# A decoder layer's cross attention: the two heads of a pair on separate row halves of TensorE

## The edit

The first head of a pair lies on partitions 0 to 47 and the second on 64 to 111, in both `keys` and `qm`. `qm` has no zero blocks and its two memsets are gone. A score matmul takes 48 rows instead of 96; each of the four products becomes two matmuls of 48 rows and 112 columns, the first head's into one bank and the second head's into the other. The order of the heads in a bank changes with it, and the places in `weigh_rows` and `weighted` follow. A key read of 32 partitions becomes two of 16. Tiles named spare keep the memory addresses of the rest.

```diff
--- before.py
+++ after.py
@@ -66,7 +66,8 @@
 QB = ((4, 5), (7, 7))
 
 NP = H // 2
-PR = 6 * DH
+PR = 3 * DH
+ROWS = (slice(0, PR), slice(P // 2, P // 2 + PR))
 ONE = 2 * B * D + 4 * KB * T + BH * D + D + 6 * HALF + NF * D
 LOW = (KB * HH * S + KB * NK * HH * S + NP * (SK + 1) + 2 * H + H * DH + KB * S)
 PAD = 2 * B * D + 4 * KB * T - LOW
@@ -191,9 +192,11 @@
         khl = sb("khl", [P, 2, KB, SK + 1], F32R, to=two)
         cxt = (sb("cxt0", [P, KB, SK], to=two), cxt1)
         mask_in = sb("mask_in", [S, 2, SK], I32, to=two)
-        qm[0] = sb("qm0", [P, NP, 2, S], F32R, to=two)
+        qm[0] = sb("qm0", [P, NP, S], F32R, to=two)
+        sb("spare0", [P, NP, S], to=two)
         keys[0] = sb("keys0", [P, NP, SK + 1], F32R, to=two)
-        qm[1] = sb("qm1", [P, NP, 2, S], F32R, to=two)
+        qm[1] = sb("qm1", [P, NP, S], F32R, to=two)
+        sb("spare1", [P, NP, S], to=two)
         vs = sb("vs", [KT, 2, NK, H, VW], to=two)
         two.close()
 
@@ -250,7 +253,7 @@
         k_done, khi_ready, k_out, v_done, v_out = (
             sem("k_done"), sem("khi_ready"), sem("k_out"), sem("v_done"), sem("v_out"))
         mb_ready, mb_some, bv_added = sem("mb_ready"), sem("mb_some"), sem("bv_added")
-        q_written, k_written, q_zero = sem("q_written"), sem("k_written"), sem("q_zero")
+        q_written, k_written = sem("q_written"), sem("k_written")
         q_in = [sem(f"q_in{n}") for n in range(2)]
         k_in = [[sem(f"k_in{n}{k}") for k in range(KB)] for n in range(2)]
         s_done, max_ready = sem("s_done"), sem("max_ready")
@@ -405,8 +408,11 @@
                 sp.wait_ge(k_written, 16 * (KB * b + k + 1))
                 ge(sp, st_done, 6 * (b - 2) + 3 * (k + 1))
                 for block, part in enumerate((0, 1, 0)):
-                    sp.dma_start(keys[b % 2][block * 2 * DH:(block + 1) * 2 * DH, k * HG:(k + 1) * HG, :].bitcast(F32),
-                                 k_dram[b % 2, part, k].rearrange("(q r) c -> r q c", q=HG)).then_inc(k_in[b % 2][k], 16)
+                    rows_k = k_dram[b % 2, part, k].rearrange("(q i d) c -> i d q c", q=HG, i=2)
+                    for i in range(2):
+                        own = slice(i * P // 2 + block * DH, i * P // 2 + (block + 1) * DH)
+                        sp.dma_start(keys[b % 2][own, k * HG:(k + 1) * HG, :].bitcast(F32),
+                                     rows_k[i]).then_inc(k_in[b % 2][k], 16)
 
             def read_q(b):
 
@@ -415,8 +421,8 @@
                 for block, part in enumerate((0, 0, 1)):
                     q = q_dram[part].rearrange("k p t -> (k p) t").rearrange("(q i d) t -> i d q t", q=NP, i=2)
                     for i in range(2):
-                        own = slice((2 * block + i) * DH, (2 * block + i + 1) * DH)
-                        sp.dma_start(qm[b % 2][own, :, i, :].bitcast(F32), q[i][:, :, seq(b)]).then_inc(q_in[b % 2], 16)
+                        own = slice(i * P // 2 + block * DH, i * P // 2 + (block + 1) * DH)
+                        sp.dma_start(qm[b % 2][own, :, :].bitcast(F32), q[i][:, :, seq(b)]).then_inc(q_in[b % 2], 16)
 
             sp.dma_start(cxt[0][:, :, :], context[0]).then_inc(in_ctx[0], 16)
             sp.dma_start(mask_in[:, 0, :], mask[0]).then_inc(in_mask[0], 16)
@@ -436,7 +442,6 @@
             sp.wait_ge(v_done, NK)
             sp.wait_ge(mb_ready, 1)
             load_batch(2)
-            sp.wait_ge(q_zero, 2)
             write_q(0)
             read_q(0)
             sp.wait_ge(p_done, 4)
@@ -490,8 +495,6 @@
 
             begin(pool, acc_done)
             link(pool.memset(nhalf[:, :], -0.5))
-            for n in range(2):
-                pool.memset(qm[n][:, :, :, :].bitcast(F32), 0.0).then_inc(q_zero, 1)
 
             def rsqrt(ln, part, bs=None):
 
@@ -541,7 +544,7 @@
                 for i in range(2):
                     heads = slice(i * HG, (i + 1) * HG)
                     v = smaxT[:, k, :].unsqueeze(1).to_broadcast([MR, HG, S])
-                    m = rowmask[0:MR, heads].unsqueeze(2).to_broadcast([MR, HG, S])
+                    m = rowmask[0:MR, i:HH:2].unsqueeze(2).to_broadcast([MR, HG, S])
                     pool.tensor_tensor(weighed[:, k, heads, :], v, m, ALU.mult).then_inc(weighed_ready, 1)
 
             def split_context(b):
@@ -1633,10 +1636,10 @@
                     if h + i == 0:
                         pe.wait_ge(q_in[b % 2], 96 * (b // 2 + 1))
                     if (h + i) % HH == 0:
-                        pe.wait_ge(k_in[b % 2][h // HH], 48 * (b // 2 + 1))
+                        pe.wait_ge(k_in[b % 2][h // HH], 96 * (b // 2 + 1))
                         ge(pe, maxT_out, 2 * b + h // HH)
                     ge(pe, max_ready, H * b + h + i - 1)
-                    mm(bank[0:S, i, 0:SK + 1], qm[b % 2][0:PR, h // 2, i, :], keys[b % 2][0:PR, h // 2, :],
+                    mm(bank[0:S, i, 0:SK + 1], qm[b % 2][ROWS[i], h // 2, :], keys[b % 2][ROWS[i], h // 2, :],
                        start=True, stop=True).then_inc(s_done, 1)
 
             def turn_max(b, k):
@@ -1652,9 +1655,9 @@
                 ge(pe, exp_done, 6 * b + u - 1)
                 for n in range(HG):
                     p = k * HG + n
-                    mm(bank[0:KT, 2 + 2 * (u % 2) + n // 2, n % 2 * 2 * S:(n % 2 + 1) * 2 * S],
-                       keys[b % 2][0:PR, p, t * KT:(t + 1) * KT],
-                       qm[b % 2][0:PR, p, :, :].rearrange("p i t -> p (i t)"), start=n % 2 == 0, stop=False)
+                    for i, r in enumerate(ROWS):
+                        mm(bank[0:KT, 2 + 2 * (u % 2) + i, n * S:(n + 1) * S],
+                           keys[b % 2][r, p, t * KT:(t + 1) * KT], qm[b % 2][r, p, :], start=n == 0, stop=False)
 
             def biases(b, u):
 
@@ -1678,8 +1681,9 @@
                 for t in range(NK):
                     for c in range(HG):
                         j = i * HG + c
+                        place = j % 2 * HG + j // 2
                         ins = mm(bank[32 * c:32 * c + VW, 6, g * S:(g + 1) * S], vs[:, b % 2, t, k * HH + j, :],
-                                 prob[:, k, t, j * S:(j + 1) * S], start=t == 0, stop=t == NK - 1)
+                                 prob[:, k, t, place * S:(place + 1) * S], start=t == 0, stop=t == NK - 1)
                 if i == 1:
                     ins.then_inc(pv_done, 1)
```

## The computation

```python
# x: 8 x 112 x 256, ctx: 8 x 375 x 256, 16 heads of 16, all fp32
def xattn(q, k, v, mask, ...):
    qh = head_split(q @ Wq.T + bq)          # 8 x 16 x 112 x 16
    kh = head_split(k @ Wk.T + bk)          # 8 x 16 x 375 x 16
    vh = head_split(v @ Wv.T + bv)
    scores = einsum('bhqd,bhkd->bhqk', qh, kh) / sqrt(16)
    scores = where(mask == 0, -inf, scores)
    probs = softmax(scores)
    return einsum('bhqk,bhkd->bhqd', probs, vh)

x = x + attn(layernorm(x))
x = x + xattn(layernorm(x), ctx, ctx, mask)
x = x + ffn(layernorm(x))                   # 8 experts, router and gating weights
```

## Baseline

| what | value |
| --- | --- |
| time, median of 3 runs | 746.52 us |
| time of the profiled execution | 743.28 us |
| its span, first to last instruction | 741.5 us |
| mean granted clock of TensorE | 0.986 |
| TensorE matmuls busy | 700.4 us (94%), 4092 instructions |
| VectorE busy | 449.4 us (61%) |
| ScalarE busy | 308.9 us (42%) |
| GpSimd busy | 371.7 us (50%) |
| chain of waits, TensorE's share | 75% |
| same, score matmuls (L1639) | 2% |
| same, products (L1655) | 2% |
| DMA | 41717 packets, 60.81 MB |

### Its profile

One profiled execution on the slowest core, in us unless ns is written; L12 is line 12 of the kernel. 1 busy time (PEld: TensorE's weight loads), 2 busy tenths in 40 slices (PEclk: granted clock), 3 DMA queues, 4 the chain that ended last, 5 costly groups with the idle time before them and its releaser, 6 DMA issues.

```text
span 741.5 us, 12176 instructions
## 1 busy us (share of the span) xinstructions
PE 700.4 (94%) x4092; PEld 610.7 (82%) x4092; DVE 449.4 (61%) x884; ACT 308.9 (42%) x500; POOL 371.7 (50%) x412
## 2 busy tenths in 40 slices
PE   4999999889999779989999999999999999999996
PEld 2679767767888569978999999999999999999995
DVE  3674446536665835565656656656756765766755
ACT  1445333534444524424434533533534534444430
POOL 5634324545553622463845745754755664655421
PEclk9999998999999979999999999999999999999999
DMA  8264026635643004310220220210211211201001
GB/s 311 60 204 121 1 89 179 163 99 176 197 129 103 1 1 187 121 63 1 85 86 0 85 77 8 85 62 23 85 45 40 85 31 53 85 19 67 1 0 50
DMA packets 41717, 60.81 MB, mean 82 GB/s; under 512 B 9832, under 2 KB 31208, under 8 KB 41296
## 3 DMA queue, kind: packets, MB, share of 16 engines
q1 hardware_dynamic: 41680, 60.33, 26.1%
HBM read 51.37 MB, written 8.94 MB: 81 GB/s over the span
## 4 chain that ended last, share of the span: by engine, by line
PE 75%; DVE 3%; issue 2%; ACT 1%; POOL 0%; DVEq 0%; ACTq 0%
PE bank L1513 25%; PE bank L1880 19%; PE bank L1855 16%; PE bank L1681 3%; PE bank L1639 2%; PE bank L1655 2%; PE bank L1820 2%; PE bank L1595 2%; PE bank L1665 2%; DVE x L1031 1%; ACT prob L811 1%; PE bank L1557 0%; DVE scored L1183 0%; PE bank L1690 0%; PE bank L1646 0%
## 5 line engine op out<-in xcount | busy, mean ns | idle before, releaser
L672 POOL TENSOR_TENSOR wlo<-raw,whi 128x512 fp32r<-128x512 f32 x28 | 37.9, 1352 | 149.1 <-ACT whi L939 149.1
L1513 PE MATMUL bank<-qhl,whi 128*128 128x448 f32 x352 | 102.8, 374 | 2.9 <-DVE qhl L1271 2.9
L961 ACT ACTIVATE hhi<-hidw 128x896 fp32r<-128x896 f32 x56 | 53.2, 950 | 118.2 <-PE bank L1880 118.2
L1389 DVE TENSOR_TENSOR hidw<-bank,sg 128x448 f32<-128x448 f32 x112 | 69.6, 621 | 42.6 <-PE bank L1513 42.6
L1397 DVE TENSOR_TENSOR hlo<-hidw,hhi 128x896 fp32r<-128x896 f32 x56 | 65.7, 1174 | 43.3 <-ACT hhi L961 43.3
L1380 DVE TENSOR_TENSOR sg<-bank,kept 128x448 f32<-128x448 f32 x112 | 69.3, 618 | 33.2 <-PE bank L1855 33.0
L1880 PE MATMUL bank<-hhi,wlo 128*128 128x448 f32 x228 | 83.7, 367 | 0.0
L1183 DVE CUSTOM_DVE_ANT_0 scored<-bank,mbias 112x375 f32<-112x375 f32 x128 | 65.1, 546 | 30.3 <-PE bank L1639 28.1
L1880 PE MATMUL bank<-hlo,whi 128*128 128x448 f32 x228 | 83.4, 366 | 0.0
L1880 PE MATMUL bank<-hhi,whi 128*128 128x448 f32 x228 | 83.3, 365 | 0.0
L1513 PEld LDWEIGHTS bank<-qhl,whi 128*128 128x128 f32 x352 | 67.4, 193 | 9.2 <-issue 3.5
(11 more groups left out here) (219 smaller groups left out, 1618.2 us busy)
## 6 DMA issues: line engine op xcount, KB each, us to landing
keys<-k_dram SPq DMA_DIRECT2D x48, 188.0 KB, 3.3
raw<-gate SPq DMA_DIRECT2D x16, 512.0 KB, 4.6
raw<-up SPq DMA_DIRECT2D x16, 512.0 KB, 5.5
raw<-down SPq DMA_DIRECT2D x16, 512.0 KB, 6.4
k_dram<-khl SPq DMA_DIRECT2D x16, 376.0 KB, 2.9
cwb<-cw_dram SPq DMA_DIRECT2D x1, 3584.0 KB, 12.4
qm<-q_dram SPq DMA_DIRECT2D x48, 56.0 KB, 2.7
wsq<-square SPq DMA_DIRECT2D x4, 512.0 KB, 10.5
```

The source lines that it names most:

```text
L672: pool.tensor_tensor(down_pair(wlo, n), down_raw(n), down_pair(whi, n).bitcast(F32), ALU.subtract).then_inc(d_lo, 1)
L961: act.activation(hhi[:, c, :].rearrange("p (h t) -> p h t", h=2), hidw[:, 2 * c:2 * c + 2, :], ACT.Copy)\
L1389: dve.tensor_tensor(hidw[:, k, :], bank[:, 2 + k % 2, 0:HALF], sgs[n % 2][:, (C11, C12, C21, C22)[k], :], ALU.mult).then_inc(block_out, 1)
L1513: last = mm(o, w, m, start=i == 0, stop=i == n - 1)
```

## A guess before measuring

TensorE was taken to set the pace in the attention stage. Savings of 8.6 and 5 us less 9.6 us added gave 4 us off 746.5 us, taken as 3 for waits: 743.5 us, between 733 and 756.

## Measured

Run time went up by 1.3%.

| | before | with the change |
| --- | --- | --- |
| time, median | 745.7 us (4 runs) | 755.4 us (4 runs, 753.05 to 757.1) |
| ratio, 95% interval | 1 | 1.0128 [1.0092, 1.0165] |
| profiled execution / its span | 743.28 / 741.5 us | 753.05 / 751.3 us |
| mean granted clock of TensorE in it | 0.986 | 0.975 |
| matmul instructions | 4092 | 4284 |

The kernel became 1.3% slower. In the two profiled executions hardly anything moved up to 103 us of the span; at the first router matmul after the attention (`gates`) the changed kernel is 10.1 us late (275.4 against 265.3 us), and the experts take as long as before.

A forecast was written before the change was run, and what follows sets the result against it.

The forecast's parts named there:

- Products: Attention products on TensorE: eight of 112 columns take 0.25 us, against 0.43 for four of 224; 48 x 0.18 = 8.6 us saved.
- Changes of tiling: TensorE switching between whole array and tiles in attention: about 12 more a batch, 8 x 12 x 0.10 = 9.6 us added.
- Scores: Attention score pairs: 0.20 us instead of 0.34 to 0.35, 64 x 0.15 = 9.6 us, 5 counted because of waits for maxima.
- Layout and key reads: Key reads become twice as many DMAs of half the size and two memsets go; neither was counted.
- The rival named for the other side: Attention row tiles do not overlap, weight loads limit: nothing saved, 9.6 us stay, about 756 us; slower by over 0.5%: 0.32.

## Review

### Why the prediction was wrong

The forecast was 743.5 us, 3 us less than before. The kernel took 755.4 us against 745.7 us, 9.7 us more. The main cause of the outcome is that each change of TensorE between its whole array (or column tiles) and two row tiles costs about 0.14 us, twelve more of them come with each of the eight batches, and the tiled products save nothing that would pay for it. A middle batch at full clock takes 18.3 us instead of 17.4 us. A lower clock adds to it, with a share of about a third.

**Products, 8.6 us forecast as saved: nothing was. This is the first step that failed.** It took the moving columns (224, then 112) for the limit and estimated 0.25 us for eight products, after the weighted values, whose column tiles run at once. They took 0.47 us, the four before 0.43 us. The limit of the eight was the load of 125 weight columns, about 0.107 us for each couple; the weighted values load only 17 columns each and so were no measure for it. Before, the load and the moving of 224 columns came to about the same 0.109 us, so halving the columns only made the matmul wait for its weights. With 224 columns put into the row-tiled products a couple still took 0.11 us. The two tiles do run at once; it was the wrong quantity that they halved.

**Changes of tiling, 12 a batch at 0.10 us: the count was right, the price about 0.04 us short.** Three kernels give it as an estimate. With the products tiled alone a middle batch took 1.6 us more than with nothing tiled, for 11 more changes; with the scores tiled alone 0.96 us more, for 13 changes and 8 pairs; with both 0.9 us more, for 12. Together they fit 0.14 us for a change, 0.1 us saved by a pair and 0.01 us added by a group of products. The kernels with one kind tiled also test it: 0.14 and 0.1 us had been read from the changed kernel alone, and put their batches 1.5 and 1.0 us above the one with nothing tiled, before they ran. The price is an average over the places. Some of it is seen directly: behind a lone pair of scores between two bias groups the first whole-array matmul has no weights loaded ahead and its group is 0.10 us longer, and the group in front of the pair is 0.10 us longer too, so the way through all of them takes 1.46 us instead of 1.25. The forecast read the price from one side only, the way into the column tiles, and took the way out for the same. The Trainium skill says in "TensorEngine Tiling (Array Packing)", section "Tiling Modes", that changing the mode drains the engine; the traces agree in that every change costs time, and they show the weight load as a part of it. How much of the rest is the draining is not shown. The 0.04 us more make almost 4 us in 96 changes.

**Scores, 5 us forecast as saved: right in kind.** Where scores and products share the tiling, a pair mostly takes 0.24 to 0.27 us, and took 0.34 to 0.54 before. By the fit above the 64 pairs save some 7 us. But with the scores tiled alone the kernel took 754.85 us (1.0105 of the one before), since in most places each pair pays for two changes; with the products tiled alone it took 758.27 us (1.0162).

**Layout and key reads, counted as nothing: right.** With the new rows and twice as many reads, but everything on the whole array, the kernel took 742.59 us, ratio 0.9957 [0.9923, 0.9991].

**The clock was not in the forecast.** In the changed kernel's trace the granted clock halves (1.2 instead of 2.4 GHz) for 10.2 us from 113 us (6.8 us before) and for 10.2 us from 147 us (not at all before). A kernel in which whole-array matmuls fill TensorE's 1.6 us of waiting at 146 us didn't have the second of these, and its batch was 3.5 us shorter, but other stretches came and its time was that of the changed kernel (755.45 us); kernels with the same wait left open ran at full clock there too, so the wait is not shown as the cause. The clock's share can be estimated by comparing runs of about one clock: with a mean clock of 0.970 to 0.975 five runs of the kernel before have a median of 749.1 us and the four of the changed one 755.4 us. So about 6.3 of the 9.7 us are there at equal clock, which fits the 0.9 us in each of eight batches, and about 3.4 us go with the lower clock. Single runs at the same clock differ by 3 to 8 us, so this split is rough. With scores, products or both tiled the runs had a median clock of 0.972 to 0.976 and with nothing tiled 0.988, but 19 runs of the kernel before 0.979, and the single run with 224 columns in each tiled product 0.984. That row tiles lower the clock is therefore suggested and not shown, and the reason stays open.

**The rival named for the other side had the time right, 756 us, in part by luck.** It said that the tiles would not overlap because the weight loads bound, so that nothing would be saved. The loads do bound, yet the tiles overlap. The scores did save, and the dearer changes and the lower clock, neither of them in the rival, made up for it.

### What to carry to other kernels

Before splitting a matmul over row tiles, compare its moving time with its weight load: at 125 weight columns the loads came 0.107 us apart, and a matmul of 224 columns already went at that pace, so fewer moving columns for each load gained nothing. Count the changes between tilings in program order and price each at about 0.14 us; a row-tiled group has to save more than two of them, so tile whole runs of neighbours or none. When a pair is moved to save a change, look first at which engine's pace set its place.

### What the runs showed of the hardware that was not expected

- Weight loads of 125 columns follow each other every 0.107 to 0.109 us whether they fill 48 rows or 96, and two tiles load at once without slowing each other. With 112 weight columns and only 16 moving ones the router's matmuls start every 0.098 us.
- A load is prepared ahead behind a running matmul of the same rows: with 224 columns in a row tile a couple took 0.11 us in all, about as long as the load alone.
- Four matmuls of one tile followed by four of the other run nearly side by side, mostly 1 to 15 ns apart; the engine works ahead across tiles.
- A run's time goes with TensorE's clock even for one kernel: the kernel before took 741.1 to 744.4 us in twelve runs at a mean clock of 0.984 or more, and 749 us in two at 0.971.
